# Decoder layer on one core: convolution taps from PSUM with the first tap on ScalarE, output bias as a one-row product, second PSUM banks for odd feed-forward chunks, new instruction orders

## The chip, the cores and the metric

The kernel runs on one core of a Trainium2 chip. The core has five engines with queues of their own, which meet only through semaphores: TensorE (PE, with its weight loads PEld), VectorE (DVE), ScalarE (ACT), GpSimd (POOL) and SyncE (SP), which here only starts DMA transfers. The metric is the device time of one execution in microseconds.

## What is computed

One decoder layer for x of 4 x 512 x 512 and a context of 4 x 512 x 256, in float32:

```python
x = x + attention(layernorm(x))        # 16 heads of 32, causal, distance bias; scores / sqrt(32); output product + bo
# second part, context c, gate z = layernorm(x):
xc = conv1d(c @ in_proj.T, taps=4, causal, per channel)      # 512 channels
u  = silu(xc + conv_b)
dt_low, B, C = split(u @ x_proj.T, [16, 16, 16])
dt = softplus(dt_low @ dt_proj.T + dt_b);  A = -exp(A_log)   # A: 512 x 16
state = state * exp(dt * A) + (dt * u) * B                   # scan over 512 positions, 16 states
y = sum_n(state_n * C_n) + D * u
x = x + (y * silu(z)).T
x = x + ffn(layernorm(x))              # silu(gate) * up, down; 1408 hidden; int weights minus 128, times scales
```

## The kernel before

The program has two parts. `mixers` does attention and the scan for the four batches, `feed_forward` does the last line for the four batches.

**mixers.** For each batch b the attention is cut into 32 pairs of heads and query blocks. A pair goes score (TensorE), max (VectorE, `row_max`), exps (ScalarE), turn (TensorE transposes), turned (ScalarE, `empty_pt`), weigh (TensorE). The scan runs over 16 states: POOL makes dt*u*B (`product`, L1236), ScalarE the decay (`decay`), VectorE scans two channels' rows in one instruction and two instructions a state (`scan`, L908), TensorE transposes the state (`turn_state`, `state`), VectorE adds it up times C (`add_states`, L917 and L921, reading PSUM). While batch b is in attention its states are scanned, and the in-projection, convolution and step sizes of batch b+1 are prepared: in-projection (`in_project`), a copy to SBUF (`in_out` on ScalarE, L1070, into the tile dt), the first tap with the bias (`convolve`, s = 0, L855, into du), three more taps (s = 1 to 3, L858), tanh (ScalarE, L1144), u (VectorE, L869), then x-projection, exponentials, logarithm and the products near, mask, less, more, sum, du.

The output bias: `out_bias` multiplies the value bias, spread over 128 columns (`bvr`), with the output weights into a PSUM bank once, in the first cycle; VectorE adds bo to it (`bo_out`, L972); POOL adds the sum to x of each batch (`add_bo`, L1210). `out_project` makes the four output products of a row block and `add_heads` adds them to x.

PSUM has eight banks. Outside attention three of them (ring B) serve the projections in turn; between the first score and the last weigh of a batch, one bank (ring D, bank 5) serves q, k, the denominators, the in-projection and what follows it. A ring's next use waits until the engine in the table `EMPTIER` has emptied the bank.

The order of every engine's work in `mixers` is written out by hand, as tables of step names: OPENING (before the first attention), CYCLE (used three times, a + marks the next batch) and CLOSING. Each engine walks its table in order; a wait holds all that stands behind it on that engine. SP's table orders the DMA issues: `load_b` brings a row of B, `stack0` and `stack1` stack the rows of heads for the scores (seven transfers each), `store_x2` stores a finished batch.

**feed_forward.** For each batch f, TensorE takes the 11 chunks m of 128 hidden units in order: the gate product of chunk m (8 matmuls into bank 4), the up product (8 into bank 5), then the down product of chunk m-1 (8 into banks 0 to 3). ScalarE makes tanh of the gate (L1567) into fa, VectorE multiplies (`chunk`: fa L1486, h L1489, hhi L1497, hlo L1499). The gate product of the next chunk waits for the multiplication L1486 of this one, the up product for L1489. VectorE also normalizes the next batch after chunk 5 (`norm`) and, at the end of a batch, splits the next batch's columns and scales and adds the output (`tail`, L1508 and L1510). Banks 6 and 7 hold the transposes of the next batch (`columns_of`).

Of the kernel before, what the change touches and what calls it, by code (L numbers as in the profile page):

```python
# [15 lines left out]
P = 128  # L16
# [92 lines left out]
def cut(a, k):  # L109
# [9 lines left out]
        xnT.1.0 xnT.2.0 xnT.3.0 q.0.0 q.0.1 q.0.2 q.0.3 k.0.0 k.0.1 k.0.2 k.0.3 q.1.0 q.1.1 q.1.2 q.1.3 k.1.0 k.1.1 k.1.2 k.1.3 v.0.0 v.0.1 v.0.2  # L119
        v.0.3 turn_state.0.0 turn_state.0.1 v.1.0 v.1.1 v.1.2 v.1.3 v.2.0 turn_state.1.0 turn_state.1.1 v.2.1 v.2.2 v.2.3 v.3.0 v.3.1 v.3.2  # L120
        turn_state.2.0 v.3.3""",
    "DVE": """
        conv.0.0 conv.0.1 stats1.0 conv.0.2 stats1.1 stats1.2 conv.0.3 conv.1.0 conv.1.1 conv.1.2 conv.1.3 conv.2.0 conv.2.1 conv.2.2 conv.2.3
        conv.3.0 u.0 conv.3.1 conv.3.2 u.1 conv.3.3 u.2 u.3 CT_out.0 near.0 near.1 near.2 near.3 stats1.3 var1.0 mask.0 mask.1 mask.2 sum.0 sum.1
        sum.2 mask.3 du.0 du.1 sum.3 du.2 du.3 scan.0.0 scan.0.1 add_state.0.0 scan.1.0 scan.1.1 add_state.0.1 add_state.1.0 add_state.1.1 scan.2.0
        scan.2.1 add_state.2.0 scan.3.0""",
    "ACT": """
        xin_out.0 xin_out.1 tanh.0 xin_out.2 xin_out.3 tanh.1 tanh.2 tanh.3 xdbl_out.0 dt_out.0 dt_out.1 exp.0 exp.1 dt_out.2 dt_out.3 exp.2 exp.3
        ln.0 rows1.0 rows1.1 rows1.2 rows1.3 xnT_out.0 xnT_out.1 xnT_out.2 xnT_out.3 q_out.0 decay.0.0 k_out.0 decay.0.1 decay.1.0 decay.1.1
        split_hi.0 q_out.1 k_out.1 v_out.0 decay.2.0 decay.2.1 v_out.1 v_out.2 decay.3.0 decay.3.1 v_out.3 decay.4.0""",  # L130
    "POOL": """
        rstd1.0 less.0 less.1 more.0 less.2 less.3 more.1 more.2 more.3 product.0 product.1 product.2 split_lo.0 product.3""",
    "SP": """
        store_b.0 load_b.0 load_b.1 load_b.2 load_b.3 stack0.0 stack1.0 load_b.4 load_b.5""",
# [5 lines left out]
        turn_state.2.1 score.0 score.1 q.2.0 q.2.1 q.2.2 q.2.3 turn.0 turn.1 score.2 weigh.0 score.3 k.2.0 k.2.1 turn.2 turn_state.3.0 weigh.1 weigh.2  # L140
        score.4 turn.3 k.2.2 k.2.3 turn.4 score.5 turn_state.3.1 q.3.0 weigh.3 turn.5 score.6 q.3.1 weigh.4 score.7 turn_state.4.0 q.3.2 q.3.3 weigh.5
        turn_state.4.1 turn.6 turn.7 k.3.0 score.8 k.3.1 k.3.2 turn_state.5.0 k.3.3 turn_state.5.1 turn.8 weigh.6 weigh.7 den.0.0 score.9 score.10
        rec.0.0 turn.9 weigh.8 xin+.0.0 score.11 xin+.0.1 turn_state.6.0 turn.10 xin+.1.0 xin+.1.1 score.12 weigh.9 turn.11 turn.12 turn_state.6.1
        score.13 weigh.10 weigh.11 xin+.2.0 turn.13 score.14 score.15 weigh.12 xin+.2.1 weigh.13 turn_state.7.0 turn_state.7.1 turn.14 turn.15 den.1.0
        weigh.14 score.16 score.17 weigh.15 turn.16 xin+.3.0 xin+.3.1 turn.17 turn_state.8.0 turn_state.8.1 score.18 score.19 weigh.16 weigh.17
        turn.18 turn.19 rec.1.0 score.20 score.21 weigh.18 weigh.19 turn.20 score.22 weigh.20 xdbl+.0.0 xdbl+.0.1 turn.21 turn.22 score.23 xdbl+.0.2
        turn_state.9.0 score.24 xdbl+.0.3 weigh.21 dt+.0.0 turn_state.9.1 turn.23 CT+.0.0 turn_state.10.0 turn_state.10.1 den.2.0 score.25 dt+.1.0
# [35 lines left out]
        split_lo+.0 product+.2 product+.3""",  # L183
    "SP": """
        load_ctx+.0 load_wo.0 stack0.1 load_b.6 load_b.7 stack1.1 load_b.8 stack0.2 stack1.2 load_b.9 load_b.10 load_b.11 load_b.12 stack0.3 load_b.13
        stack1.3 load_b.14 load_b.15 store_b+.0 load_x+.0 load_b+.0 load_b+.1 load_b+.2 load_wv+.0 stack0+.0 load_b+.3 load_b+.4 load_b+.5 stack1+.0
        store_x2.0 load_res+.0""",
}

# [1460 lines left out]
```

## Time and profile before

| | |
|---|---|
| three runs | 1310.95, 1311.65, 1315.2 us |
| the profiled execution | 1308.29 us, span 1306.3 us |
| TensorE busy | 1081.8 us (83% of the span) |
| VectorE busy | 1081.8 us (83%) |
| ScalarE busy | 626.1 us (48%) |
| POOL busy | 489.9 us (38%) |

A profile page shows one execution. Lines like L908 are lines of the kernel. A group gives the time an instruction was in execution, which can include time in which it was held; the idle time before it is given apart, with the instruction that ended it. Matmuls in float32 have two records each in the mixers.

### The profile page before, as it was taken

The page shows a single profiled execution, that of the slowest core. Times are in us where ns is not written, and L with a number is a line of the kernel's source. Part 1 is how long each engine was busy: PE and PEld are TensorE (multiplying, and loading weights), DVE is VectorE, ACT ScalarE, POOL GpSimd, SP SyncE. Part 2 cuts the span into 40 slices and gives each one's busy share as a digit, 9 for nine tenths or more (in the row PEclk, how much of TensorE's full clock was granted, in tenths as well). Part 3 has the DMA queues.
Part 4 walks back from the last instruction along what each step waited for, and adds up shares of the span by engine and source line. Part 5 has one row for each costly group of instructions (what it writes and reads, how often), then busy time and mean ns, then how long its engine had stood idle before and what let it go on. Part 6 is the DMA issues. An engine that isn't in the chain of part 4 may idle for free. (4 is left out here: it accounts for less than half of the span.)

```text
span 1306.3 us, 16034 instructions
## 1 busy us (share of the span) xinstructions
PE 1081.8 (83%) x5721; PEld 733.3 (56%) x5721; DVE 1081.8 (83%) x1166; ACT 626.1 (48%) x1295; POOL 489.9 (38%) x163
## 2 busy tenths in 40 slices
PE   5669878879978787898878798987685898989897
PEld 1336555545556455455655545656454677777785
DVE  5589799999999899998999899888899775555644
ACT  2716456654556576256746734675754421111110
POOL 0643424665453258453442944546672000000000
PEclk8779888689989878998888789998886799999999
DMA  6033022011522111144211112444420202020000
GB/s 217 30 79 108 19 64 57 19 57 42 177 73 74 41 43 49 41 111 148 53 52 53 49 41 74 130 110 134 143 84 25 107 1 97 1 81 16 32 33 33
DMA packets 39325, 91.23 MB, mean 70 GB/s; under 512 B 7064, under 2 KB 7340, under 8 KB 36432
## 3 DMA queue, kind: packets, MB, share of 16 engines
q1 hardware_dynamic: 39248, 90.23, 22.9%
q8 instruction: 46, 0.75, 0.2%
q14 instruction: 31, 0.25, 0.1%
HBM read 56.52 MB, written 8.59 MB: 50 GB/s over the span
## 5 line engine op out<-in xcount | busy, mean ns | idle before, releaser
L1236 POOL TENSOR_TENSOR S<-du,Bbc 128x2048 f32<-128x2048 f32 x64 | 304.7, 4767 | 387.5 <-PE ps L755 313.1
L908 DVE TENSOR_TENSOR_SCAN S<-dA,S 128x1024 f32<-128x1024 f32 x128 | 424.4, 3332 | 5.1 <-POOL S L1236 5.1
L755 PE MATMUL ps<-ident,S 128*128 128x128 f32 x1024 | 169.3, 314 | 92.0 <-DVE S L908 50.4
L755 PEld LDWEIGHTS ps<-ident,S 128*128 128x128 f32 x1024 | 134.8, 161 | 152.5 <-DVE S L908 74.7
L1132 ACT ACTIVATE dA<-dt,A_c 128x511 f32<-128x511 f32 x256 | 166.1, 712 | 50.7 <-DVE S L908 47.8
L921 DVE SCALAR_TENSOR_TENSOR yT<-ps,CT,yT 128x512 f32<-128x512 f32 x240 | 169.2, 740 | 22.1 <-PE ps L755 20.0
L1110 ACT ACTIVATE probs<-ps,nmax 128x128 f32<-128x128 f32 (+3 forms) x256 | 132.0, 523 | 91.5 <-DVE nmax L899 91.1
L1390 PE MATMUL ps<-xhi,whi 128*128 128x512 f32 x352 | 143.4, 407 | 15.9 <-DVE fa L1486 12.6
L1390 PE MATMUL ps<-xlo,whi 128*128 128x512 f32 x352 | 142.2, 404 | 0.0
L724 PE MATMUL ps<-ident,probs 128*128 128x128 f32 x640 | 103.2, 304 | 38.1 <-ACT probs L1110 38.0
L899 DVE TENSOR_REDUCE nmax<-ps 128x2 f32<-128x256 f32 (+3 forms) x128 | 101.0, 811 | 37.2 <-PE ps L715 37.0
L1567 ACT ACTIVATE fa<-ps,sg_c 128x512 f32<-128x512 f32 x44 | 30.3, 690 | 206.7 <-PE ps L1390 206.7
L607 PE MATMUL ps<-wvo,xnT 128*128 128x512 f32 x256 | 126.8, 641 | 0.0
L724 PEld LDWEIGHTS ps<-ident,probs 128*128 128x128 f32 x640 | 81.1, 156 | 72.1 <-ACT probs L1110 57.9
L1120 ACT ACTIVATE PT<-ps 128x256 f32<-128x256 f32 (+3 forms) x128 | 89.5, 702 | 65.1 <-PE ps L724 51.6
L739 PE MATMUL ps<-PT,v 128*32 128x128 f32 x1280 | 96.9, 293 | 5.1 <-ACT PT L1120 5.0
L1486 DVE SCALAR_TENSOR_TENSOR fa<-fa,ps 128x512 f32<-128x512 f32 x44 | 30.2, 687 | 72.1 <-ACT fa L1567 72.1
L1390 PEld LDWEIGHTS ps<-xhi,whi 128*128 128x128 f32 x352 | 68.3, 194 | 35.5 <-DVE fa L1486 11.7
L739 PEld LDWEIGHTS ps<-PT,v 128*32 128x32 f32 x1280 | 66.2, 115 | 34.9 <-issue 20.4
L607 PEld LDWEIGHTS ps<-wvo,xnT 128*128 128x128 f32 x256 | 50.9, 210 | 57.6 <-issue 56.1
L713 PE MATMUL ps<-heads 98*128 98x128 f32 (+2 forms) x192 | 74.1, 406 | 5.4 <-ACT PT L1120 4.2
L1390 PEld LDWEIGHTS ps<-xlo,whi 128*128 128x128 f32 x352 | 68.2, 194 | 16.3
(128 smaller groups left out, 1735.2 us busy)
## 6 DMA issues: line engine op xcount, KB each, us to landing
heads<-parts SPq DMA_DIRECT2D x192, 128.0 KB
Bbc<-b_rows SPq DMA_DIRECT2D x64, 256.0 KB, 3.4
weights<-in_ffn_w SPq DMA_DIRECT2D x11, 768.0 KB, 5.5
rows<-in_x SPq DMA_DIRECT2D x4, 1024.0 KB, 5.4
wvo<-in_WvT SPq DMA_DIRECT2D x4, 1024.0 KB, 5.0
residual<-in_x SPq DMA_DIRECT2D x4, 1024.0 KB, 5.5
wvo<-in_WoT SPq DMA_DIRECT2D x4, 1024.0 KB, 8.4
x_dram<-residual SPq DMA_DIRECT2D x4, 1024.0 KB, 4.1
```

The lines of the kernel that those rows point to most:

```text
L607: mm = pe.matmul(ring.bank(job)[0:rows, :], lhsT, rhs, start=(i == 0), stop=(i == count - 1))
L724: mm = pe.transpose(cut(ps[:, 2 * (p % 2) + a, :], jk), cut(probs[:, p % 2, a, :], jk), ident[:])
L739: mm = pe.matmul(pv[r, i * P:(i + 1) * P], v[:, jk, g * P + HD * hh:g * P + HD * hh + HD], cut(PT[:, p % 2, a, :], jk), start=(jk == 0), s ...
L755: mm = pe.transpose(cut(ps[:, 6 + t % 2, :], c), cut(S[:, G % SRING, c, :], t), ident[:])
L899: dve.tensor_reduce(nmax[:, p % 2, :], ps[:, 2 * (p % 2):2 * (p % 2) + 2, 0:cols], AX.X, ALU.max, negate=True).then_inc(maxed.sem, 1)
L908: dve.tensor_tensor_scan(flat(S[:, G % SRING, c, :]), flat(dA[:, G % 2, c, :]), flat(S[:, G % SRING, c, :]), 0.0, ALU.mult, ALU.add).then_ ...
L921: dve.scalar_tensor_tensor(out=yT[:, t, :], in0=ps[:, 6 + t % 2, :], scalar=CT[b % 2][:, t, n:n + 1], in1=yT[:, t, :], op0=ALU.mult, op1=A ...
L1110: ins = act.activation(probs[:, p % 2, a, 0:cols], ps[:, 2 * (p % 2) + a, 0:cols], ACT.Exp, bias=nmax[:, p % 2, a:a + 1], accum_out=den[:, ...
L1120: act.activation(PT[:, p % 2, :, 0:cols], ps[:, 2 * (p % 2):2 * (p % 2) + 2, 0:cols], ACT.Copy).then_inc(pt_emptied.sem, 1)
L1132: ins = act.activation(dA[:, G % 2, c, 1:], dt[b % 2][:, c, 1:], ACT.Exp, scale=A_c[:, c, n:n + 1])
L1236: pool.tensor_tensor(S[:, G % SRING, :, :], du[b % 2][:], Bbc[:, G % BRING, :].unsqueeze(1).broadcast_to([P, KC, SEQ]), ALU.mult).then_inc ...
L1390: mm = pe.matmul(o, r(a), r(b), start=(first and i == 0), stop=(last and i == len(terms) - 1))
```

## The change

Four things change.

1. *Convolution.* The copy of the in-projection to SBUF is gone. ScalarE does the first tap straight from PSUM (`first_tap`, step tap, with weight and bias as per-channel operands) into du; VectorE does the other three taps with one input from PSUM and one from SBUF. The bank is emptied by the last tap (`conv_end`) instead of the copy.
2. *Output bias.* The value bias times the output weights has one row instead of 128; bo is kept as one row, and each row block of the output projection begins with a product of a column of ones and that row, so it has five products instead of four. The addition on POOL is gone, and so is spreading the bias.
3. *Feed-forward.* Odd chunks use banks 6 and 7 for gate and up, and fa has two halves. A chunk's gate and up products wait for the chunk two before.
4. *Orders.* The tables OPENING, CYCLE and CLOSING are new for all five engines.

```diff
     "SP": """
-        store_b.0 load_b.0 load_b.1 load_b.2 load_b.3 stack0.0 stack1.0 load_b.4 load_b.5""",
+        store_b.0 load_b.0 load_b.1 load_b.2 load_b.3 stack0.0 load_b.4 load_b.5 stack1.0""",
...
-    EMPTIER = {"q": "act", "k": "act", "xin": "act", "dt": "act", "xdbl": "act", "CT": "dve", "bo": "dve", "xnT": "act", "v": "act",
+    EMPTIER = {"q": "act", "k": "act", "xin": "dve", "dt": "act", "xdbl": "act", "CT": "dve", "bo": "dve", "xnT": "act", "v": "act",
...
             if t == 0:
-                D.wait_emptied(pe, ("rec", b, k))
-            part(("wo", b, t), k, KC, cut(xnT[:, k, :], t), wvo[:, k, :])
+                if k > 0:
+                    D.wait_emptied(pe, ("rec", b, k - 1))
+                elif b == 0:
+                    ring_of("bo", 0, 0).wait_emptied(pe, ("bo", 0, 0))
+            if k == 0:
+                part(("wo", b, t), 0, KC + 1, ones[:], bo_r[:])
+            else:
+                part(("wo", b, t), k, KC + 1, cut(xnT[:, k - 1, :], t), wvo[:, k - 1, :])
...
-                part(("bo", 0, 0), k, KC, cut(bvr, k), wvo[:, k, :])
+                part(("bo", 0, 0), k, KC, bv_c[:, k:k + 1], wvo[:, k, :], rows=1)
...
         def convolve(b, c, s):
             L = TAPS - 1
-            xc, acc = dt[b % 2], du[b % 2]
-            if s == 0:
-                ring_of("xin", b, c).wait_emptied(dve, ("xin", b, c))
-                if c == 0 and b >= 2:
-                    dve.wait_ge(dBu_done, STATE * (b - 1))
-                ins = dve.tensor_scalar(acc[:, c, :], xc[:, c, :], cw_c[:, c, L:L + 1], cb_c[:, c:c + 1], ALU.mult, ALU.add)
+            job, acc = ("xin", b, c), du[b % 2]
+            if s == 1:
+                ring_of(*job).wait_filled(dve, job)
+                tap_done.wait(dve, "tap", b, c)
             else:
                 conv_done.wait(dve, "conv", b, (c, s - 1))
-                ins = dve.scalar_tensor_tensor(out=acc[:, c, s:], in0=xc[:, c, 0:SEQ - s], scalar=cw_c[:, c, L - s:L - s + 1],
-                                               in1=acc[:, c, s:], op0=ALU.mult, op1=ALU.add)
-            ins.then_inc(conv_done.sem, 1)
+            ins = dve.scalar_tensor_tensor(out=acc[:, c, s:], in0=ring_of(*job).bank(job)[:, 0:SEQ - s], scalar=cw_c[:, c, L - s:L - s + 1],
+                                           in1=acc[:, c, s:], op0=ALU.mult, op1=ALU.add)
+            if s < L:
+                ins.then_inc(conv_done.sem, 1)
+            else:
+                ins.then_inc(ring_of(*job).done(job), 1)
...
-            act.activation(dt[b % 2][:, c, :], ring.bank(job), ACT.Copy).then_inc(ring.done(job), 1)
+                act.wait_ge(dBu_done, STATE * (b - 1))
+            act.activation(du[b % 2][:, c, :], ring.bank(job), ACT.Identity, bias=cb_c[:, c:c + 1],
+                           scale=cw_c[:, c, TAPS - 1:TAPS]).then_inc(tap_done.sem, 1)
...
-        def add_bo(b):
-            if b == 0:
-                ring_of("bo", 0, 0).wait_emptied(pool, ("bo", 0, 0))
-            pool.wait_ge(xr_loaded.sem, xr_loaded.at(b, 16))
-            pool.tensor_tensor(x1[:], x1[:], bo_b[:].unsqueeze(1).broadcast_to([P, TT, DIM]), ALU.add).then_inc(bo_added.sem, 1)
...
+    def gate_bank(m):
+        return ps[:, 4 + 2 * (m % 2), :]
+
+    def up_bank(m):
+        return ps[:, 5 + 2 * (m % 2), :]
...
-                if m > 0:
-                    pe.wait_ge(gate_done.sem, gate_done.at(f, m))
-                else:
+                if m >= 2:
+                    pe.wait_ge(gate_done.sem, gate_done.at(f, m - 1))
+                elif m == 0:
                     gate_done.before(pe, f, MC)
...
-                if m > 0:
-                    pe.wait_ge(h_done.sem, h_done.at(f, m))
-                else:
+                if m >= 2:
+                    pe.wait_ge(h_done.sem, h_done.at(f, m - 1))
+                elif m == 0:
                     h_done.before(pe, f, MC)
...
-                if m > 0:
-                    act.wait_ge(h_done.sem, h_done.at(f, m))
+                if m >= 2:
+                    act.wait_ge(h_done.sem, h_done.at(f, m - 1))
```

What stands in a row on VectorE in the opening, from the first tap on. Before (L855 first tap, L858 further taps, L818 statistics of x):

```order
L855 TENSOR_SCALAR du<-dt,cw_c,cb_c 128x512
L858 SCALAR_TENSOR_TENSOR du<-dt,cw_c,du 128x511
L818 BN_STATS stats<-rows 128x6
L858 SCALAR_TENSOR_TENSOR du<-dt,cw_c,du 128x510
L818 BN_STATS stats<-rows 128x6 x2
L858 SCALAR_TENSOR_TENSOR du<-dt,cw_c,du 128x509
L855 TENSOR_SCALAR du<-dt,cw_c,cb_c 128x512
L858 SCALAR_TENSOR_TENSOR du<-dt,cw_c,du 128x511
```

After (L859 further taps, L821 statistics):

```order
L859 SCALAR_TENSOR_TENSOR du<-ps,cw_c,du 128x511
L859 SCALAR_TENSOR_TENSOR du<-ps,cw_c,du 128x510
L859 SCALAR_TENSOR_TENSOR du<-ps,cw_c,du 128x511
L859 SCALAR_TENSOR_TENSOR du<-ps,cw_c,du 128x509
L821 BN_STATS stats<-rows 128x6
L859 SCALAR_TENSOR_TENSOR du<-ps,cw_c,du 128x510
L859 SCALAR_TENSOR_TENSOR du<-ps,cw_c,du 128x511
L859 SCALAR_TENSOR_TENSOR du<-ps,cw_c,du 128x509
```

The first taps are gone, the other three read ps, and the taps of the next channel stand between those of the one before.

VectorE in the first cycle, where the convolution of the next batch begins. Before (L908 scan, L899 maxima, L921 sums of states):

```order
L908 SCALAR_TENSOR_TENSOR S<-dA,S 128x1024
L855 TENSOR_SCALAR du<-dt,cw_c,cb_c 128x512
L921 SCALAR_TENSOR_TENSOR yT<-ps,CT,yT 128x512 x2
L899 TENSOR_REDUCE nmax<-ps 128x2
L858 SCALAR_TENSOR_TENSOR du<-dt,cw_c,du 128x511
L858 SCALAR_TENSOR_TENSOR du<-dt,cw_c,du 128x510
L858 SCALAR_TENSOR_TENSOR du<-dt,cw_c,du 128x509
L921 SCALAR_TENSOR_TENSOR yT<-ps,CT,yT 128x512 x2
L899 TENSOR_REDUCE nmax<-ps 128x2
L908 SCALAR_TENSOR_TENSOR S<-dA,S 128x1024
```

After (L910 scan, L901 maxima, L923 sums of states):

```order
L901 TENSOR_REDUCE nmax<-ps 128x2 x2
L859 SCALAR_TENSOR_TENSOR du<-ps,cw_c,du 128x511
L859 SCALAR_TENSOR_TENSOR du<-ps,cw_c,du 128x510
L859 SCALAR_TENSOR_TENSOR du<-ps,cw_c,du 128x509
L910 SCALAR_TENSOR_TENSOR S<-dA,S 128x1024 x2
L923 SCALAR_TENSOR_TENSOR yT<-ps,CT,yT 128x512 x2
L859 SCALAR_TENSOR_TENSOR du<-ps,cw_c,du 128x511
L859 SCALAR_TENSOR_TENSOR du<-ps,cw_c,du 128x510
L859 SCALAR_TENSOR_TENSOR du<-ps,cw_c,du 128x509
L901 TENSOR_REDUCE nmax<-ps 128x2 x2
```

The three taps of a channel now stand in one row, and the two halves of a scan too; before, maxima and sums stood between them.

SP's queue at the end of the first cycle, from the load of the value weights on. Before:

```order
L498 DMA wvo<-in_WvT 128x2048
L512 DMA heads<-parts 32x2x512 x6
L515 DMA heads<-slopes 2x1024
L529 DMA Bbc<-b_rows 128x512 x3
L512 DMA heads<-parts 32x2x512 x6
L515 DMA heads<-slopes 2x1024
L533 DMA x_dram<-residual 128x2048
L484 DMA residual<-in_x 128x4x512
```

After (heads<-parts and heads<-slopes are one stack0 or stack1, x_dram<-residual is the store of x2):

```order
L496 DMA wvo<-in_WvT 128x2048
L510 DMA heads<-parts 32x2x512 x6
L513 DMA heads<-slopes 2x1024
L527 DMA Bbc<-b_rows 128x512 x2
L531 DMA x_dram<-residual 128x2048
L510 DMA heads<-parts 32x2x512 x6
L513 DMA heads<-slopes 2x1024
L527 DMA Bbc<-b_rows 128x512 x2
L482 DMA residual<-in_x 128x4x512
```

One of the two stacks of heads, stack0, now stands behind the store of x2; before, both stood ahead of it.

## Rows read from the trace of the kernel before

**Rows 1.** Stages: length; busy PE, PEld, DVE, ACT, POOL (instructions); granted clock; DMA share, GB/s.

```profile
0.00:57.30 57.30, 31.86 (x75) 14.05 (x76) 32.20 (x60) 25.30 (x37) 13.56 (x14) 0.82 0.41 136
57.30:1013.00 955.70, 785.67 (x4526) 509.32 (x4524) 871.59 (x824) 546.00 (x1188) 473.33 (x146) 0.87 0.25 74
1013.00:1306.30 293.30, 264.27 (x1121) 209.97 (x1121) 178.02 (x283) 54.80 (x71) 3.02 (x3) 0.95 0.12 44
```

**Rows 2.** One line each: count, shortest/median/longest ns, first and last start, forms.

```profile
L908 DVE TENSOR_TENSOR_SCAN S<-dA,S x128: 2221/2281/6615, 61.9 to 988.1; 128x1024 f32<-128x1024 f32 x128
...
L855 DVE TENSOR_SCALAR du<-dt,cw_c,cb_c x16: 521/532/4733, 11.7 to 684.6; 128x512 f32<-128x512 f32 x16
...
L858 DVE SCALAR_TENSOR_TENSOR du<-dt,cw_c,du x48: 703/748/4835, 12.3 to 688.7; 128x511 f32<-128x511 f32 x16, 128x510 f32<-128x510 f32 x16, 128x509 f32<-128x509 f32 x16
```

**Rows 3.** Timeline, POOL and VectorE near 178 us: start, duration, instruction.

```profile
178.12 4.74 POOL L1236 TENSOR_TENSOR S<-du,Bbc 128x2048 f32<-128x2048 f32 x1 [8.24 <-DMA Bbc<-b_rows]
...
178.40 4.73 DVE L855 TENSOR_SCALAR du<-dt,cw_c,cb_c 128x512 f32<-128x512 f32 x1
```

**Rows 4.** Grouped instructions: busy us, mean ns | idle before, releasers.

```profile
L908 DVE TENSOR_TENSOR_SCAN S<-dA,S 128x1024 f32<-128x1024 f32 x128 | 424.4, 3332 | 5.1 <-POOL S L1236 5.1
...
L1236 POOL TENSOR_TENSOR S<-du,Bbc 128x2048 f32<-128x2048 f32 x64 | 304.7, 4767 | 387.5 <-PE ps L755 313.1 <-DVE du L891 46.0 <-DMA Bbc<-b_rows 28.3
...
L921 DVE SCALAR_TENSOR_TENSOR yT<-ps,CT,yT 128x512 f32<-128x512 f32 x240 | 169.2, 740 | 22.1 <-PE ps L755 20.0
...
L858 DVE SCALAR_TENSOR_TENSOR du<-dt,cw_c,du 128x511 f32<-128x511 f32 (+2 forms) x48 | 39.7, 827 | 0.9
...
L1210 POOL TENSOR_TENSOR residual<-residual,bo_b 128x2048 f32<-128x2048 f32 x4 | 24.1, 6024 | 0.0
...
L855 DVE TENSOR_SCALAR du<-dt,cw_c,cb_c 128x512 f32<-128x512 f32 x16 | 12.7, 796 | 3.1 <-ACT dt L1070 3.1
...
L1033 ACT ACTIVATE qk<-ps,bq_c 128x512 f32<-128x512 f32 x16 | 10.9, 681 | 12.9 <-PE ps L607 12.9
...
L1070 ACT ACTIVATE dt<-ps 128x512 f32<-128x512 f32 x16 | 9.5, 599 | 11.1 <-PE ps L607 11.1
```

**Rows 5.** Timeline, VectorE in the opening: the first and last row of the convolution.

```profile
11.71 0.55 DVE L855 TENSOR_SCALAR du<-dt,cw_c,cb_c 128x512 f32<-128x512 f32 x1 [3.05 <-ACT dt L1070]
...
25.46 1.47 DVE L869 SCALAR_TENSOR_TENSOR u<-dt,du 128x512 f32<-128x512 f32 x2
```

**Rows 6.** Timeline, TensorE in the last output projection.

```profile
971.31 8.72 PE L607 MATMUL ps<-wvo,xnT 128*128 128x512 f32 x18
```

**Rows 7.** Timeline, SP's queue at the end of the first cycle.

```profile
323.94 3.81 SPq L512 DMA_DIRECT2D heads<-parts  x6
```

**Rows 8.** Waits of TensorE from 1013 us on: total, times, longest.

```profile
PE ps L1390 <- DVE fa L1486: 12.6, 6, 3.0
```

**Rows 9.** Chain that ended last, in order of time: start, duration.

```profile
1239.83 54.43 PE ps L1390 x232
```

**Rows 10.** Timeline, three places of the feed-forward stage; in brackets the idle time before.

```profile
1064.61 0.68 DVE L1486 SCALAR_TENSOR_TENSOR fa<-fa,ps 128x512 f32<-128x512 f32 x1
...
1065.43 0.77 PE L1390 MATMUL ps<-xhi,whi 128*128 128x512 f32 x1 [3.02 <-DVE fa L1486]
...
1134.94 0.68 DVE L1486 SCALAR_TENSOR_TENSOR fa<-fa,ps 128x512 f32<-128x512 f32 x1
...
1136.98 0.69 DVE L1499 TENSOR_TENSOR hlo<-h,hhi 128x512 fp32r<-128x512 f32 x1
...
1168.68 0.68 DVE L1486 SCALAR_TENSOR_TENSOR fa<-fa,ps 128x512 f32<-128x512 f32 x1
...
1169.41 0.50 PE L1390 MATMUL ps<-xhi,whi 128*128 128x512 f32 x1 [2.34 <-DVE fa L1486]
```

**Rows 11.** Busy time in 8 us, TensorE: busy (instructions), granted clock.

```profile
1064.00:1072.00 8.00, 6.57 (x22) 0.79 0.00 0
```

**Rows 12.** Waits of VectorE from 57 to 1013 us.

```profile
DVE nmax L899 <- PE ps L715: 37.0, 28, 3.8
```

More of the change, by code:

```diff
@@ L131 @@
+        decay.3.0 q_out.1 k_out.1 split_hi.0 decay.3.1 decay.4.0 v_out.0 v_out.1 v_out.2 v_out.3""",
     "POOL": """
-        rstd1.0 less.0 less.1 more.0 less.2 less.3 more.1 more.2 more.3 product.0 product.1 product.2 split_lo.0 product.3""",
+        rstd1.0 less.0 less.1 less.2 less.3 more.0 more.1 more.2 more.3 product.0 product.1 product.2 split_lo.0 product.3""",
     "SP": """
-        store_b.0 load_b.0 load_b.1 load_b.2 load_b.3 stack0.0 stack1.0 load_b.4 load_b.5""",
+        store_b.0 load_b.0 load_b.1 load_b.2 load_b.3 stack0.0 load_b.4 load_b.5 stack1.0""",
@@ L144 @@
[L144 to L147, printed above, removed]
@@ L180 @@
     "POOL": """
-        product.4 split_lo.1 product.5 product.6 split_lo.2 product.7 product.8 product.9 product.10 split_lo.3 product.11 product.12 product.13
-        less+.0 less+.1 less+.2 more+.0 more+.1 less+.3 more+.2 more+.3 product.14 add_bo.0 rstd1+.0 product.15 product+.0 product+.1 rstd2.0
-        split_lo+.0 product+.2 product+.3""",
+        product.4 split_lo.1 product.5 split_lo.2 product.6 product.7 product.8 split_lo.3 product.9 product.10 product.11 product.12 less+.0 less+.1
@@ L184 @@
+        more+.0 more+.1 less+.2 less+.3 more+.2 more+.3 product.13 product.14 rstd1+.0 product.15 product+.0 product+.1 rstd2.0 split_lo+.0 product+.2
+        product+.3""",
     "SP": """
-        load_ctx+.0 load_wo.0 stack0.1 load_b.6 load_b.7 stack1.1 load_b.8 stack0.2 stack1.2 load_b.9 load_b.10 load_b.11 load_b.12 stack0.3 load_b.13
-        stack1.3 load_b.14 load_b.15 store_b+.0 load_x+.0 load_b+.0 load_b+.1 load_b+.2 load_wv+.0 stack0+.0 load_b+.3 load_b+.4 load_b+.5 stack1+.0
-        store_x2.0 load_res+.0""",
+        load_wo.0 stack0.1 load_ctx+.0 load_b.6 load_b.7 load_b.8 stack1.1 load_b.9 stack0.2 stack1.2 load_b.10 load_b.11 stack0.3 store_b+.0 stack1.3
@@ L810, in _ @@
         dve.tensor_scalar(bq_c[:], bq_c[:], HD ** -0.5, None, ALU.mult).then_inc(small_done, 1)
-        for k in range(KC):
-            dve.tensor_scalar(cut(bvr, k), ident[:], 0.0, bv_c[:, k:k + 1], ALU.mult, ALU.add).then_inc(small_done, 1)
+        dve.memset(ones[:], 1.0).then_inc(small_done, 1)
         dve.wait_ge(act_small, 1)
@@ L944, in _ @@
                 convolve(b, *n)
+            if what == "conv_end":
+                convolve(b, n, TAPS - 1)
             if what == "u":
@@ L971, in _ @@
                 ring.wait_filled(dve, job)
-                dve.tensor_tensor(bo_b[:], ring.bank(job), bo_b[:], ALU.add).then_inc(ring.done(job), 1)
+                dve.tensor_tensor(bo_r[:], ring.bank(job)[0:1, :], bo_r[:], ALU.add).then_inc(ring.done(job), 1)
             if what == "recip":
@@ L1139, in _ @@
                 empty_pt(b, n)
-            if what == "xin_out":
-                in_out(b, n)
+            if what == "tap":
+                first_tap(b, n)
             if what == "tanh":
-                conv_done.wait(act, "conv", b, (n, TAPS - 1))
+                ring_of("xin", b, n).wait_emptied(act, ("xin", b, n))
+                if n == 0 and b >= 2:
+                    dt_done.wait(act, "du", b - 2, KC - 1)
                 act.activation(dt[b % 2][:, n, :], du[b % 2][:, n, :], ACT.Tanh).then_inc(conv_tanh.sem, 1)
```

196 lines of the change are left out of this document (99 added, 97 removed).

## The prediction

> **What bounds the kernel now.** I read the busy time by stage, then the grouped instructions, then who waited for whom, then the timeline of single places. The profiled execution took 1308.3 us, a span of 1306.3 us and 2.0 us around it; the sum below is made against it. TensorE and VectorE are equally busy over the whole span, but the three stages differ [rows 1]. In the opening (0 to 57 us) nothing is full: it is one chain of convolution, projection, exponentials, logarithm and products. In the middle (57 to 1013 us, four batches of attention with the state scan of the next batch woven in) VectorE is busy 871.6 of 955.7 us, TensorE 785.7 and POOL 473.3: VectorE sets the pace. In the feed-forward stage (from 1013 us) TensorE is busy 264 of 293 us and VectorE 178: TensorE sets the pace.
>
> VectorE's busy time in the middle is not all work. A scan half takes 2.28 us at the median and up to 6.6, the first tap 0.53 and up to 4.73 [rows 2]. The long ones are those that begin while POOL runs: the first tap of 178.40 us lasts 4.73 us and ends with the POOL product of 178.12 us that lasts 4.74 [rows 3]. So the records of VectorE hold waits. For the scans they come to 424.4 - 128 x 2.28 = 133 us [rows 2, 4]; with the 84 us in which VectorE is idle, about 217 us of the middle are waits.
>
> The Trainium skill, "SBUF — State Buffer", section "Who interferes with whom", has a rule for this: a VectorE instruction with two SBUF inputs, or in a two-port mode, and a GpSimd instruction that reads SBUF exclude each other for a whole instruction. The pair in [rows 3] agrees.
>
> **The change, part by part.**
>
> *Convolution, opening.* From 11.71 to 26.93 us VectorE issues 23 instructions of the convolution, of u and of the statistics [rows 5], 0.66 us each. Four first taps leave VectorE and one statistics step moves behind u: 18 x 0.66 = 11.9 us instead of 15.2, 3.3 us less. The taps now run on ScalarE with two per-channel operands, about 0.68 us (a bias form from PSUM) instead of 0.60 (the copy) [rows 4], which gives back 0.1. The chain behind u is the same. **-3 us**, between -4 and -1.
>
> *Convolution, in the three middle cycles.* Twelve first taps leave VectorE. All sixteen cost 12.7 us [rows 4]; four at 0.55 are the opening's, so 10.5 us are here, 6.4 of work (12 x 0.53) and 4.1 of waiting for POOL. The other 48 taps cost 39.7 us, 3.8 over 48 medians of 0.748 [rows 2, 4]. They now read one input from PSUM; the state sums, which do that already, average 0.740 us in 240 executions, amid all POOL products [rows 4], so I price a tap as before and take the waits as avoidable. What was waited for in a tap may be waited for by the next scan: 6.4 us are sure as work, 14.3 the most, **-10 us** taken, half of the waits. ScalarE, busy 546 of 956 us [rows 1], hides its own 0.1 us per tap; were that cover gone, it would cost 1 us.
>
> A rule of the skill speaks against reading PSUM: in "VectorE: DVE Perf Modes", section on the TRN2 errata, the fixed cost of a VectorE instruction is 62 cycles more from PSUM than from SBUF. As an estimate from that page it is 0.065 us a tap and 3 us over 48; by the rows above it is nothing, and the sum goes by the rows.
>
> *Output bias.* POOL loses four additions, 24.1 us in all [rows 4]. No wait of VectorE for it is put down in the trace, so I credit nothing; if each held up one scan half for its 6.0 us, its loss would give 24. TensorE gains 16 products of one row. They stream 512 columns like the products of the output projection, of which 18 records (two to a product) take 8.72 us [rows 6], 0.97 us each, 15.5 us in all. The first of the four in a batch can run ahead of the last head, 12 lie behind it: 11.6 us. TensorE's idle time (785.7 busy of 955.7 in the middle) and VectorE's queued scans and state sums hide it; uncovered it costs those 11.6. Ends -24 and +12, taken **0**. The value bias's own four products stream as many columns as before, in the same place: no change.
>
> *SP's queue.* At the end of each cycle the seven transfers that stack the first heads of the next batch move behind the store of x2, which waits for the last addition of the batch. Issue of six of them takes 3.81 us [rows 7], and with the seventh and the landing beside the 1 MB store I estimate twice that, 7 to 9 us. The first scores wait for both. After that addition VectorE has three scan halves and a pair of state sums, 3 x 2.28 + 2 x 0.74 = 8.3 us [rows 2, 4]. So 0 to 3 us over three cycles, 14 if the store holds the heads up fully; **+2 us**.
>
> *Orders.* Every other instruction of the mixers is permuted too. The trace of before cannot show it. What an order can touch are the 217 us of waits; what it can do badly is turn cover into idle time. I take **-8 us**, 4% of them, since VectorE's work behind each wait of its plan is unchanged and POOL's and VectorE's demands both shrink; ends -35 and +25.
>
> *Feed-forward.* TensorE waits six times for the gate product of a chunk, 12.6 us in all [rows 8]: three times because VectorE is in the norm of the next batch, three times because it is in the tail of the last one. With a second pair of banks, TensorE goes on with the next chunk's gate and up, 16 products of 54.43 / 232 = 0.235 us [rows 9], 3.75 us, before it needs the split h. VectorE needs 2.73 us from the gate product to the end of the split (1134.94 to 1137.67) [rows 10]. After the first norm: TensorE is ready at 1062.4, has done the next chunk by 1066.2, and the split is there at 1064.61 + 2.73 = 1067.3: 1.2 us left of 3.02. After a tail: ready at 1167.07, done at 1170.8, split at 1168.68 + 2.73 = 1171.4: 0.6 left of 2.34. The other two norms leave nothing. So 3.0 of 12.6 stay, -9.6. In the 8 us from 1064 the granted clock is 0.79, so part at 1.2 GHz instead of 2.4: 22 products start in 6.57 us where 28 would at 0.235 [rows 11], about 1.5 us lost, and a second such stretch follows a tail; with shorter waits 0 to 3 of it comes back. **-11 us**, between -6 and -13. The rest of the stage (its start, the transposes, the final tail) is untouched.
>
> *Sum.* -3 - 10 + 0 + 2 - 8 - 11 = -30: 1278 us for an execution like the profiled one. The median of the runs is 3.4 us above that execution, so **1281 us**.
>
> **Rivals.**
>
> *The shared access is the bound.* Then it counts that POOL's 24.1 us and VectorE's taps leave it, 24.1 + 39.7 + 12.7 less 11 in the opening, 65 us. If POOL and VectorE took turns without a gap all of it would come off in place of 10 + 8: 1308.3 - 3 - 65 + 2 - 11 = 1231, 1235 as a median. For it: the 133 us in the scans. Against: POOL is idle 313 us waiting for TensorE's transposes [rows 4], and VectorE waits 37 us for scores [rows 12]. Partly so: 1235 to 1264.
> This is what the rule of the SBUF page would do here at its strongest; the rows bear it out for single pairs, not for the whole.
>
> *Feed-forward alone.* The mixers' gain is eaten by new waits, because attention's chain of scores, maxima and exponentials, not VectorE's sum of work, sets the cycle: 1308.3 - 3 + 2 - 11 + 3.4 = 1300, range 1296 to 1308. For it: those 37 us. Against: VectorE at 91% in the middle. If the second banks too did not do what they say, 1308 to 1312.
>
> *Bank 5.* Slower. Inside attention one bank serves q, k, denominators, in-projection and the projections behind it, in turn. It was free 0.6 us after an in-projection (the copy, [rows 4]); now it is held through the tap and three VectorE steps, 0.68 + 3 x 0.67 = 2.7 us, +2.1, and for the fourth channel, whose steps have a scan, two state sums and two maxima between them, about 8 us more. Per batch 3 x 2.1 + 8 = 14, over three 43 us. If TensorE stood for all of it and VectorE behind it: 1308.3 - 3 - 10 + 2 - 11 + 43 + 3.4 = 1333. It turns the result slower once more than 26 of the 43 show. Against: the order puts scores and transposes between the uses of the bank.
>
> **How the numbers follow.** About 0.3% (4 us) is what a measurement of this kernel can tell from no change. Forecast, 1264 to 1296: 0.58. Shared access, 1235 to 1264: 0.20. Feed-forward alone, 1296 to 1312: 0.15. Bank 5, above 1312: 0.07. The range runs from 1250 to 1306 us and leaves out the strongest part of the second case (0.08) and the upper ends of the last two (0.10). Faster by over 0.3% (below 1307.7): 0.58 + 0.20 + 0.11 = 0.89; within: 0.05; slower: 0.06.
>
> **What would show it.** Right: the feed-forward stage 9 to 13 us shorter, with waits of TensorE for the gate product under 4 us in all; the taps at 0.70 to 0.75 us with no long ones; no addition on POOL; the first scan some 3 us earlier; VectorE's sum in the middle lower by 15 to 25 us. Wrong: TensorE idle ahead of an in-projection or of the denominators until a tap has ended (bank 5); VectorE idle ahead of the first maximum of a batch (SP's queue); scans with a mean over 3.4 us (the lock's waits moved to them); or a mean well under 3.0, the shared access given back more than I credit.

## The result, and the profile after

The changed kernel takes 1235.4 us (1232.9 to 1237.7) beside 1313.4 for the kernel before on the same chip: ratio 0.940 [0.937, 0.944]. The forecast of 1281 us had the direction, but the gain is 78 us instead of 30 and the time lies below the range. It is the time of the strongest form of the rival "the shared access is the bound"; its reasons hold only in part, as told below.

The profiled execution took 1237.7 us, a span of 1235.4. Its three stages, in the columns of [rows 1]:

```profile
0.00:57.00 57.00, 22.28 (x49) 9.02 (x50) 27.80 (x53) 23.61 (x34) 13.21 (x15) 0.77 0.39 132
57.00:953.30 896.30, 768.04 (x4584) 494.92 (x4584) 757.09 (x812) 549.58 (x1191) 455.42 (x142) 0.91 0.28 79
953.30:1235.40 282.10, 259.09 (x1121) 206.53 (x1121) 176.73 (x283) 54.71 (x71) 3.02 (x3) 0.98 0.13 46
```

The middle is 59 us shorter (955.7 to 896.3), the feed-forward stage 11. VectorE lost 114 us in the middle, of which 6.4 are the work of the twelve first taps. TensorE is now the busier engine there, though at a higher clock (0.91, before 0.87): it does 58 more recorded products in 18 us less busy time. The groups, in the columns of [rows 4]:

```profile
L910 DVE TENSOR_TENSOR_SCAN S<-dA,S 128x1024 f32<-128x1024 f32 x128 | 324.8, 2559 | 11.7 <-POOL S L1237 10.8 <-ACT dA L1137 0.8
...
L1237 POOL TENSOR_TENSOR S<-du,Bbc 128x2048 f32<-128x2048 f32 x64 | 311.8, 4875 | 299.3 <-PE ps L759 218.0 <-DMA Bbc<-b_rows 48.0 <-DVE du L893 33.2
...
L901 DVE TENSOR_REDUCE nmax<-ps 128x2 f32<-128x256 f32 (+3 forms) x128 | 101.6, 815 | 65.5 <-PE ps L719 65.3
...
L859 DVE SCALAR_TENSOR_TENSOR du<-ps,cw_c,du 128x511 f32<-128x511 f32 (+2 forms) x48 | 34.9, 739 | 7.9 <-ACT du L1074 7.2
```

A scan half went from 3332 to 2559 ns on average. With the median of 2.28 us [rows 2] its waits fell from 133 to 33 us, although POOL's products take as long as before. Counted in the traces, 38 of the 128 scan halves began while a POOL product ran, and now 14 do; of the taps 2 of 64 began there, and now 21 of 48. Some of that came back as idle time: VectorE waits 65.3 us for scores, before 37.0 [rows 12]. The taps, one line each, in the columns of [rows 2]:

```profile
L859 DVE SCALAR_TENSOR_TENSOR du<-ps,cw_c,du x48: 651/748/750, 12.4 to 618.5; 128x511 f32<-128x511 f32 x16, 128x510 f32<-128x510 f32 x16, 128x509 f32<-128x509 f32 x16
```

Not one of 48 took over 0.75 us; before, the longest took 4.8 at the same median.

### The profile page after: what moved, and what is told of

It is laid out like the page before. It is cut to its first block and busy times, and to the rows that moved or that the text cites. A ratio compares the mean times of both kernels' runs of the same rounds, so it can differ in the third digit from the quotient of the medians.

```text
span 1235.4 us, 16086 instructions
## 1 busy us (share of the span) xinstructions
PE 1049.4 (85%) x5753; PEld 710.5 (58%) x5753; DVE 961.6 (78%) x1147; ACT 627.9 (51%) x1295; POOL 471.6 (38%) x159
## 5 line engine op out<-in xcount | busy, mean ns | idle before, releaser
L1237 POOL TENSOR_TENSOR S<-du,Bbc 128x2048 f32<-128x2048 f32 x64 | 311.8, 4875 | 299.3 <-PE ps L759 218.0
L910 DVE TENSOR_TENSOR_SCAN S<-dA,S 128x1024 f32<-128x1024 f32 x128 | 324.8, 2559 | 11.7 <-POOL S L1237 10.8
L759 PE MATMUL ps<-ident,S 128*128 128x128 f32 x1024 | 154.9, 295 | 56.3 <-DVE yT L923 42.6
L923 DVE SCALAR_TENSOR_TENSOR yT<-ps,CT,yT 128x512 f32<-128x512 f32 x240 | 168.1, 740 | 39.3 <-PE ps L759 38.4
L759 PEld LDWEIGHTS ps<-ident,S 128*128 128x128 f32 x1024 | 123.4, 151 | 101.9 <-DVE yT L923 49.6
L901 DVE TENSOR_REDUCE nmax<-ps 128x2 f32<-128x256 f32 (+3 forms) x128 | 101.6, 815 | 65.5 <-PE ps L719 65.3
L1398 PE MATMUL ps<-xhi,whi 128*128 128x512 f32 x352 | 140.9, 400 | 6.4 <-ACT whi L1563 6.4
L605 PE MATMUL ps<-wvo,xnT 128*128 128x512 f32 x256 | 123.5, 626 | 0.0
L717 PE MATMUL ps<-heads 98*128 98x128 f32 (+2 forms) x192 | 72.0, 397 | 11.9 <-ACT PT L1125 11.6
L1216 POOL TENSOR_TENSOR parts<-qk,parts 128x1024 fp32r<-128x1024 f32 x16 | 41.4, 2590 | 94.4 <-ACT parts L1051 94.4
```

Source lines behind the costliest of these rows:

```text
L605: mm = pe.matmul(ring.bank(job)[0:rows, :], lhsT, rhs, start=(i == 0), stop=(i == count - 1))
L759: mm = pe.transpose(cut(ps[:, 6 + t % 2, :], c), cut(S[:, G % SRING, c, :], t), ident[:])
L901: dve.tensor_reduce(nmax[:, p % 2, :], ps[:, 2 * (p % 2):2 * (p % 2) + 2, 0:cols], AX.X, ALU.max, negate=True).then_inc(maxed.sem, 1)
L910: dve.tensor_tensor_scan(flat(S[:, G % SRING, c, :]), flat(dA[:, G % 2, c, :]), flat(S[:, G % SRING, c, :]), 0.0, ALU.mult, ALU.add).then_ ...
L923: dve.scalar_tensor_tensor(out=yT[:, t, :], in0=ps[:, 6 + t % 2, :], scalar=CT[b % 2][:, t, n:n + 1], in1=yT[:, t, :], op0=ALU.mult, op1=A ...
L1237: pool.tensor_tensor(S[:, G % SRING, :, :], du[b % 2][:], Bbc[:, G % BRING, :].unsqueeze(1).broadcast_to([P, KC, SEQ]), ALU.mult).then_inc ...
```

## The experiments

All times are medians; the ratio is to the kernel before, measured beside each run on the same chip (its medians are 1309.6 to 1313.9 us). Between runs that were measured beside different copies of the kernel before, the ratios are the fairer comparison; a difference of two ratios is known to about 4 to 6 us. "Old" and "new" orders are those of the kernel before and of the changed one.

| run | orders | convolution | bias | second banks | us | ratio |
|---|---|---|---|---|---|---|
| before | old | old | POOL | no | 1313.4 | 1 |
| e1_ffn_only | old | old | POOL | yes | 1296.8 | 0.986 [0.983, 0.989] |
| e2_orders_only | new | old | POOL | no | 1286.9 | 0.979 [0.977, 0.982] |
| e4_bias_orders | new | old | row | no | 1299.9 | 0.989 [0.987, 0.992] |
| e6_conv_orders | new | new | POOL | no | 1242.1 | 0.946 [0.943, 0.950] |
| e5_no_ffn | new | new | row | no | 1250.0 | 0.953 [0.950, 0.956] |
| after | new | new | row | yes | 1235.4 | 0.940 [0.937, 0.944] |
| e9_no_bias_row | new | new | POOL | yes | 1229.4 | 0.938 [0.935, 0.941] |
| e10_split_row | new | new | cheaper row | yes | 1224.1 | 0.934 [0.931, 0.936] |
| e14_no_bias | new | new | none (output lacks it) | yes | 1218.8 | 0.930 [0.926, 0.933] |
| e11_stack_first | new, one step moved | new | row | yes | 1236.9 | 0.944 [0.940, 0.948] |
| e7_sbuf_taps | new | new, taps from SBUF | row | no | 1290.9 | 0.984 [0.981, 0.987] |
| e3_parts_only | old, taps moved | new | row | no | 1380.7 | 1.051 [1.048, 1.054] |
| e8_conv_only | old, taps moved | new | POOL | no | 1368.9 | 1.043 [1.040, 1.046] |
| e12_conv_copy | old, taps moved | new, taps from SBUF | POOL | no | 1323.7 | 1.008 [1.006, 1.011] |
| e13_hoist_only | old, taps moved | old | POOL | no | 1328.1 | 1.014 [1.010, 1.018] |

My theory after the result was that the orders had been priced too low: they take the waits out of the scans. Its rival: the work that POOL and VectorE lose does it, whatever the order.

**Second banks alone (e1_ffn_only).** Lines of the feed-forward stage as in the change:

```diff
+    def gate_bank(m):
+        return ps[:, 4 + 2 * (m % 2), :]
```

> The kernel before with nothing but the second pair of banks in the feed-forward stage. By the prediction's own term it gains 11 us (6 to 13), since the two traces differ by 10.7 us in that stage; the ratio to the kernel before should be about 0.992, and TensorE's wait for the gate product should fall from 12.6 us to under 4. If instead the shorter mixers of the changed kernel are what shortened that stage (what it loads and stores, and when), this run stays within 4 us of the kernel before.

17 us faster (14 to 22). On the other kernel, e5_no_ffn against the changed kernel, they give 15 (17 by the ratios). The wait for the gate product [rows 8] is gone from TensorE's waits of that stage; here they are in the changed kernel:

```profile
PE ps L1398 <- ACT whi L1563: 6.4, 1, 6.4
PE ps L1384 <- DVE xlo L1486: 3.9, 4, 1.0
PE ps L1398 <- DVE hlo L1507: 3.7, 5, 1.2
```

The first row is the wait for the first weights, at the start of the stage; it was 3.4 us in the trace of before and lies between 3.3 and 6.6 in the runs, with and without the second banks. The third row is the wait for the split of h that the prediction left over: 3.7 us, 1.2 at the longest, foretold as 3.0 and 1.2.

**Orders alone (e2_orders_only).** The tables of the changed kernel, with the steps of the old structure:

```diff
-conv+.0.1 conv+.0.2 conv_end+.0 scan.6.0 scan.6.1
+conv+.0.0 conv+.0.1 conv+.0.2 conv+.0.3 scan.6.0 scan.6.1
```

> The kernel before with the changed kernel's orders on all five engines and none of its other edits: the first tap is on VectorE again, directly ahead of the second, the taps read SBUF, and the bias is added by POOL. Theory 'orders': the missing 40 to 50 us come from the orders, which put the scan halves where POOL is not in a product; then this run is 40 to 55 us faster than the kernel before (ratio 0.960 to 0.970), and the mean of a scan half falls from 3.33 us to under 2.8. Rival 'parts': the gain comes from the work that POOL and VectorE lose (24 us of bias additions and 52 us of taps); then this run gains under 15 us and the scans stay above 3.1 us. Third case, 'fit': an order pays only on the kernel it was searched for; then neither this run nor the next gains more than 20 us.

27 us: between the two theories. The scans do what the first one says, but the taps do the opposite. Grouped instructions of this run:

```profile
L909 DVE TENSOR_TENSOR_SCAN S<-dA,S 128x1024 f32<-128x1024 f32 x128 | 334.6, 2635 | 14.0 <-POOL S L1237 13.2 <-ACT dA L1133 0.8
...
L859 DVE SCALAR_TENSOR_TENSOR du<-dt,cw_c,du 128x511 f32<-128x511 f32 (+2 forms) x48 | 47.7, 1001 | 1.2
L856 DVE TENSOR_SCALAR du<-dt,cw_c,cb_c 128x512 f32<-128x512 f32 x16 | 34.5, 2156 | 4.0 <-ACT dt L1071 3.6
```

The scans' waits fall by 90 us with POOL's work unchanged, so it is the orders that do that: here too 14 scan halves begin in a POOL product, before 38. But the 64 taps take 82.2 us, before 52.4 [rows 4]: the new orders put them under POOL's products, where 12 of the 64 last over 1 us, before 2. In the closing stage, which has no taps, the orders gain 12 us (from its first maximum, 821.04, to the first low part of the feed-forward weights, 1021.21, against 814.67 to 1002.89); in the three cycles together 6.6.

**Parts alone, and the convolution alone, in the old orders (e3_parts_only, e8_conv_only).** A channel's taps had to move ahead of the maximum that would wait for them in a circle:

```diff
-max.12 conv+.0.1 conv+.0.2 conv+.0.3
+conv+.0.1 conv+.0.2 conv_end+.0 max.12
```

> The kernel before with the new convolution and the one-row bias product, in the old orders, and without the feed-forward edit. Steps that no longer exist are left out, and the taps of a channel are moved ahead of the maximum that would otherwise wait for them in a circle. Theory 'orders': 10 to 20 us faster than before (what my terms for the convolution and the bias allow), scans at 3.1 us or more on average. Rival 'parts': 40 to 55 us faster, scans under 2.8 us. 'Fit': within 15 us of before, or slower by the waits for bank 5.

> The kernel before with the new convolution alone in the old orders (taps moved ahead of the maxima that would wait for them in a circle). In the run with convolution and bias row in the old orders (1381 us) TensorE waits 70 us for bank 5 ahead of an in-projection or denominators. If bank 5 is what made that run slow, this one takes 1365 to 1380 us with the same waits. If the bias row did it, it falls to 1300 to 1320.

67 and 57 us slower: of the three cases the third holds, and the rival "Bank 5" of the prediction is what happens. TensorE's waits in e8_conv_only (instructions of VectorE on du are the taps):

```profile
PE ps L606 <- DVE du L855: 57.9, 10, 8.1
...
PE ps L622 <- DVE du L855: 12.9, 3, 4.4
```

70.8 us in 13 waits, the longest 8.1. In the changed kernel TensorE waits 1.9 us for taps, in 4 waits. One of these places in e8_conv_only, VectorE and then TensorE:

```profile
168.13 0.42 DVE L899 TENSOR_REDUCE nmax<-ps 128x2 f32<-128x256 f32 x1 [3.85 <-PE ps L714]
...
172.30 5.29 DVE L908 TENSOR_TENSOR_SCAN S<-dA,S 128x1024 f32<-128x1024 f32 x1
177.51 2.29 DVE L855 SCALAR_TENSOR_TENSOR du<-ps,cw_c,du 128x511 f32<-128x511 f32 x3
```

```profile
179.85 2.08 PE L606 MATMUL ps<-scr,WinT 128*128 128x512 f32 x2 [6.59 <-DVE du L855]
```

ScalarE's tap had ended at 168.59. The three taps stand in a row, but behind maxima, sums and a scan half that itself waited for POOL, and TensorE's next in-projection waits for the last of them. The bias row in place of POOL's additions (e3_parts_only) adds 12.

**What of that is the place of the taps (e12_conv_copy, e13_hoist_only).** The first lets ScalarE write a copy, from which the taps read, so that the bank is free after the copy; the second is the old kernel with only the taps moved:

```diff
+            act.activation(dt[b % 2][:, c, :], ring.bank(job), ACT.Copy).then_inc(ring.done(job), 1)
...
-            ins = dve.scalar_tensor_tensor(out=acc[:, c, s:], in0=ring_of(*job).bank(job)[:, 0:SEQ - s], scalar=cw_c[:, c, L - s:L - s + 1],
+            ins = dve.scalar_tensor_tensor(out=acc[:, c, s:], in0=dt[b % 2][:, c, 0:SEQ - s], scalar=cw_c[:, c, L - s:L - s + 1],
```

> The convolution alone in the old orders (1369 us), but ScalarE also writes a copy of the in-projection to SBUF, the taps read the copy, and bank 5 is handed on after the copy instead of after the last tap. Theory 'bank 5': the 71 us of TensorE's waits for the bank ahead of in-projections and denominators vanish, and the run falls to 1295 to 1320 us. Rival 'the hoisted taps': the taps of a channel, moved ahead of maxima, delay attention by themselves; then it stays above 1340. My term for the convolution, -10 us against the kernel before, would be 1302.

> The kernel before with one thing changed: in the three cycles the taps of a channel stand ahead of maximum 12, 14, 16 and 20, where the runs with the new convolution in the old orders had to put them. Those runs are 57 us (new convolution) and 14 us (with the copy) slower than the kernel before. If the place of the taps is what costs the 14, this run takes 1320 to 1330 us; if it is the sixteen extra copies on ScalarE, it stays within 5 us of the kernel before.

Moving the taps costs 16 us, handing the first tap to ScalarE gives 4 of them back (1328 to 1324), and the step to e8_conv_only costs 45 (1324 to 1369); by the ratios 18, 8 and 46. The last step holds the bank until the last tap, and it also saves 16 copies on ScalarE and 6 us of taps (41.3 to 35.4), so the 45 is what holding costs net of these. In e12_conv_copy no wait of TensorE for taps is left. So where the taps stand, and what they hold, is worth more than the tap that is saved.

**Bias row in the new orders (e4_bias_orders, e6_conv_orders, e5_no_ffn).**

> The kernel before with the one-row bias product and the changed kernel's orders; convolution and feed-forward stage as before. Against the run with the orders alone it tells what the four bias additions of POOL (24.1 us) cost: theory 'orders' with my term of 0 says within 4 us of that run; if each addition holds up scans for its whole 6 us, this run is 15 to 24 us faster than the run with the orders alone.

> The changed kernel without its feed-forward edit (one pair of banks again). If the second banks are worth the same on both kernels, it takes 1235 + 11 to 17 = 1246 to 1252 us, ratio 0.949 to 0.954. It is also the base for the two runs after it.

> The kernel before with the new convolution and the changed kernel's orders; bias by POOL and feed-forward stage as before. With the orders alone at 1287 us and the orders with the bias row at 1300, it tells what the row costs or gives on top of the convolution. If the row costs 13 us here too (it is on TensorE's path), this run takes about 1236, 10 to 15 us less than the run without the feed-forward edit. If POOL's 24.1 us of additions come back through the scans once the taps are out of the way, it takes 1255 to 1275, slower than that run.

The exchange of POOL's additions for the row costs 13 us with the old convolution (1287 to 1300), which neither case of the expectation allowed, and 8 with the new one (1242 to 1250). The convolution gains 45 or 50 (1287 to 1242, 1300 to 1250; 43 and 48 by the ratios), no longer 10. In e6_conv_orders the scans and taps are

```profile
L910 DVE TENSOR_TENSOR_SCAN S<-dA,S 128x1024 f32<-128x1024 f32 x128 | 336.7, 2651 | 12.6 <-POOL S L1243 11.8 <-ACT dA L1137 0.8
...
L857 DVE SCALAR_TENSOR_TENSOR du<-ps,cw_c,du 128x511 f32<-128x511 f32 (+2 forms) x48 | 34.8, 737 | 5.9 <-ACT du L1074 5.2
```

Against e2_orders_only VectorE spends 47.4 us less in taps (82.2 to 34.8) and only 2.1 more in scans: the waits did not move to the scans.

**Is it the operand in PSUM? (e7_sbuf_taps).** The edit of e12_conv_copy on e5_no_ffn: first tap on ScalarE, orders and bias row stay. The source of the other taps changes, and with it come 16 copies on ScalarE and a bank that is free earlier.

> The run without the feed-forward edit, but ScalarE writes a copy of the in-projection to SBUF behind the first tap (16 more copies of 0.6 us), the three taps of VectorE read the copy, and the bank is handed on after the copy. First tap on ScalarE, orders and bias row stay. Theory 'PSUM source': in the new orders the taps stand where POOL is in a product, and only an SBUF operand makes them wait for it; then their mean goes from 0.74 back to about 1.0 us with single ones over 3 us, VectorE loses 12 to 20 us and the run is 10 to 25 us slower than the run without the feed-forward edit. Rival 'one step fewer': what pays is that the first tap left VectorE; then the taps stay under 0.8 us or the time stays within 5 us of it. If the bank is what binds, this run is faster, since the bank comes free 2 to 8 us earlier.

41 us slower, more than the 10 to 25 expected. The taps take 70.3 us instead of 34.8, 35.5 more; scans (323.2) and maxima stay. One place shows it. In e5_no_ffn, POOL and VectorE around 150 us:

```profile
147.85 5.64 POOL L1237 TENSOR_TENSOR S<-du,Bbc 128x2048 f32<-128x2048 f32 x1 [9.73 <-PE ps L759]
...
150.38 2.30 DVE L859 SCALAR_TENSOR_TENSOR du<-ps,cw_c,du 128x511 f32<-128x511 f32 x3
```

and the same place of e7_sbuf_taps:

```profile
152.58 5.57 POOL L1234 TENSOR_TENSOR S<-du,Bbc 128x2048 f32<-128x2048 f32 x1 [11.93 <-PE ps L759]
...
155.04 5.22 DVE L859 SCALAR_TENSOR_TENSOR du<-dt,cw_c,du 128x511 f32<-128x511 f32 x3
```

From PSUM the three taps run within the product (150.38 to 152.68, the product ends at 153.49). From SBUF the three take 5.22 us instead of 2.30: they begin at 155.04 and end at 160.26, the product at 158.15, so only about the last 2 us are theirs alone. The Trainium skill, "SBUF — State Buffer", section "Who interferes with whom", says that a VectorE instruction with at most one SBUF input, outside the two-port modes, does not contend with GpSimd; this pair agrees. The whole edit is worth 41 us, of which the longer taps are 35.5; what the copies add was not tried apart.

**What the bias row costs (e9_no_bias_row, e10_split_row, e14_no_bias).**

```diff
-                part(("wo", b, t), 0, KC + 1, ones[:], bo_r[:])
+                part(("wo", b, t), 0, KC + 1, ones[:].bitcast(F32R), bo_p[:].bitcast(F32R))
```

This is the product of e10_split_row; bo_p holds the high half of the bias in row 64 and the low half in row 0. In e9_no_bias_row POOL's addition is back, in e14_no_bias the line is left out.

> The changed kernel with its output bias as before: POOL adds it to the residual rows, and no one-row product stands on TensorE. Orders, convolution and second banks stay. In the two pairs measured without the second banks the row cost 8 to 13 us (1242 against 1250 with the new convolution, 1287 against 1300 without it). Theory 'the row lies on TensorE's path': 1225 to 1230 us, 6 to 12 faster than the changed kernel. Rival 'POOL's additions come back': within 3 us of it or slower.

> The changed kernel with a cheaper bias row: the summed bias is split into a high and a low half in the reduced fp32 type, in rows 64 and 0 of an operand of 65 rows that is zero elsewhere, and one product with ones in the reduced type takes the place of the full fp32 product of one row (which is two records of 0.59 us or more each in the trace). If the row's time on TensorE is the cost, 16 products save 0.9 us each and the run is 6 to 13 us faster than the changed kernel, 1222 to 1230 us. If the row costs by its place (a wait, a bank) and not by its length, it stays within 3 us of it.

> The changed kernel without any output bias: the sixteen one-row products are left out, and POOL adds nothing, so the output lacks the bias (bo and the part from the value bias). It gives the price of the row by itself. If the row costs what it occupies on TensorE (20.5 us, of which the last runs gave 9 back for 9 less), this run takes 1214 to 1222 us; if only some of it lies on the path, 1222 to 1229; if nothing, 1235.

Without any bias the ratio is 0.930, so the row costs 14 us (0.0108 x 1312), POOL's additions in its place (e9_no_bias_row) 11, and the cheaper row 5 to 6, each known to about 6 us. The two kinds of row, changed kernel and e10_split_row:

```profile
L605 PE MATMUL ps<-bo_r,ones 1*128 1x512 f32 x32 | 20.5, 725 | 0.0
```

```profile
L606 PE MATMUL ps<-bo_p,ones 65*128 65x512 f32 x16 | 11.5, 718 | 0.0
```

9.0 us less of TensorE give about 9 us of time (ratios 0.940 and 0.934): the row lies on TensorE's path, all or most of it. e10_split_row beats both kernels, the changed one by about 9 us.

**SP's queue (e11_stack_first).**

```diff
-store_x2.0 stack0+.0
+stack0+.0 store_x2.0
```

> The changed kernel with SP's queue in the old order at the end of a cycle: the transfers that stack the first heads go ahead of the store of x2. My term for the new order was +2 us (0 to 14); then this run is 0 to 4 us faster than the changed kernel. If the store stands ahead for a reason (its landing, the residual buffer), it is slower.

No difference beyond the intervals (the old order is 1.5 us slower by the medians, 4.6 by the ratios): the order of store and stack is worth nothing that these runs can tell.

## Why the prediction was wrong

*Opening, -3.* The first maximum comes 3.9 us earlier (96.88, before 100.75), but the first scan, which the prediction named as its sign, only 0.5 (61.43, before 61.93). The orders alone begin that scan 2.8 us later (64.72), the convolution in these orders brings 2.1 of it back (62.66 in e6_conv_orders). Two traces with the same opening, before and e1_ffn_only, differ by 1.7 us, so -3 is neither confirmed nor refuted.

*Convolution in the middle, -10.* This is the step that failed most: in the new orders it is worth 45 to 50 us. The term took as its bound the waits that the taps show in the order of before ("14.3 the most"). An order that has only SBUF taps keeps them away from POOL's products (2 of 64 began in one), so that trace cannot show what a tap without the wait is worth. In the new orders the old taps wait 38 us (82.2 less 16 x 0.54 and 48 x 0.75), and the new ones not at all. That what a tap waited for "may be waited for by the next scan" did not happen either (2.1 us). In the old orders the same edit loses 57, 16 of them by the place of the taps. No one price was right for it; the prediction priced it apart from the order.

*Orders, -8.* By themselves they give 27, from 90 us less waiting in scans, and most of that is lost again: to the taps (30 us) and to waits for scores (26 us more, 62.8 in e2_orders_only). "4% of them" was no derivation. The prediction's own sign of a term too small came with the orders: a mean of the scans "well under 3.0" (2.64 in e2_orders_only, 2.56 in the changed kernel, whose VectorE is busy 114 us less in the middle, where 15 to 25 were forecast). With the opening the two terms come to -21 forecast and -70 measured (e6_conv_orders, ratio 0.946): there lie 49 us, about all of the 48 that the sum missed; the other terms missed by less and nearly cancel.

*Output bias, 0.* The row costs 14 and POOL's additions cost 11; in four pairs the exchange loses 3 (within the noise), 8, 12 and 13. "TensorE's idle time ... and VectorE's queued scans and state sums hide it" is the failed step, though the losses stay about at the end of +12 that it named. It was also mis-sized: the 16 products occupy TensorE for 20.5 us, not 15.5; three of them ran at a granted clock of 0.50 to 0.59, mostly the lower level of 1.2 GHz, with records of 1056 to 1218 ns. That no wait of VectorE was put down to the additions did not make them free, as the waits are inside the scans: 336.7 us with them, 324.8 without.

*SP's queue, +2.* Nothing that the runs can tell, within its range.

*Feed-forward, -11.* The stage is 11.2 us shorter by the windows of [rows 1] and its row above. The left-over waits came as worked out, 3.7 us for 3.0. The granted clock of the stage went from 0.95 to 0.98. By the medians of whole runs the edit is worth 15 to 17, more than the traces of single executions show (a span 7.2 and 11.9 us shorter). Most of the first gap is the choice of executions: the traced one of before ran 5.1 us under its median, that of e1_ffn_only 4.5 above. Between traces whose wait for the first weights is alike, the stage from ScalarE's first split of weights on is 12 us shorter (289.5 in e5_no_ffn, 277.2 in the changed kernel). What the other 3 to 5 us are was not settled.

*The rivals.* "Shared access" gave the right time, 1235, with half the right reason, and in part by luck. Its taps count in full (41 us for their source with the copies), but its bias additions for 11 of 24, and the row in their place costs more than that; the orders, which it left at nothing, count for 27. Its errors cancel. "Bank 5" is real in the old orders: 45 us. That 43 were foretold is luck, as those were for the new orders, and from other holds. In the new orders the holds came about as foretold: from the end of an in-projection to the last tap 3.2 to 4.1 us for three channels of a batch and 12.1 for the fourth, but TensorE waits 1.9 us in all. So the prediction's reason against it ("scores and transposes between the uses") fits: for the fourth channel the bank is held longest, and no wait of TensorE follows it. In the old orders the holds are 6.0 to 16.4 us, 10.9 on average, because VectorE begins a channel's taps up to 13.3 us after ScalarE's tap, in the new ones at most 1.5. That the three taps stand in one row is not what differs: in both, they do so in three of four channels. "Feed-forward alone" had the waits for scores right, which rose from 37.0 to 65.3 us, but not their weight.

What stays open: which of the moves in the tables empties the scans. The orders of the engines fit only together, and none was tried by itself.

## What to carry to other kernels

Where two engines exclude each other, an edit that frees an instruction from the lock is worth what an order can then put under the other engine's long instruction, not what the instruction waits for today; price it together with the order. A buffer held longer is to be priced by the order in which its next users stand: the same edit cost 57 us in one order (16 of them for moving its taps) and gained 45 in another. A one-row product is not small: its price is its columns, on the engine whose path it joins.

## What was not expected of the hardware

A product of one row streams as long as one of 128 rows, as the prediction had counted on: its records take 585 ns at the least, those of the output projection 592. In the reduced fp32 type one record of 65 rows took the place of two.

A tap of VectorE takes 748 ns at the median whether its first input is in SBUF or in PSUM. The Trainium skill, "VectorE: DVE Perf Modes", section on the TRN2 errata, has 62 cycles more from PSUM; an estimate from that page is that the 48 taps would lose 3 us; by the measurement they lose nothing.

TensorE's granted clock in the middle followed the rest: 0.87 before, 0.91 after. No run changed the clock alone, so what it gives is not told apart.
